# A recommendation tower on one core: the second tile's pairwise products move to the layers' PSUM banks, and three groups of row transposes move ahead of products

### What is the reference?

```python
# 2048 rows of a batch, 27 tables of 128-wide fp32 rows, 16 dense values
e = jnp.stack([tbl_f[ids[:, f]] for f in range(27)], axis=1)     # (2048, 27, 128)
interactions = jnp.einsum('bnd,bmd->bnm', e, e)                  # 27x27 products of each batch row
i, j = jnp.triu_indices(27, k=1)
z = interactions[:, i, j]                                        # (2048, 351)
h = jnp.concatenate([z, dense_ctx], axis=1)                      # (2048, 367)
h = jnp.maximum(h @ W_top1 + b_top1, 0.0)                        # 512
h = jnp.maximum(h @ W_top2 + b_top2, 0.0)                        # 256
y = h @ W_top3                                                   # 1
```

### What does the change do?

The eight banks are the same in number. The second tile's products are written to the two banks that the layers use (`lm`, of which `mb` is now a view); the packed inputs of both tiles are transposed into `gb` instead of `mb`. The second tile's products no longer wait for VectorE's turn of the first tile's (`s_zt`), but for the copy of the previous pair's result out of `mb[1]` (`s_y`), and that wait goes from `transpose_inputs`. The last three groups of row transposes of a pair (tile 1, groups 2, 3, 4) each come earlier in TensorE's order.

```diff
         tb = [bank(f"tb{i}") for i in range(2)]
+        xb = [bank(f"xb{i}") for i in range(2)]
+
         gb = bank("gb", 2)
-        xb = [bank(f"xb{i}") for i in range(2)]
-        mb = [bank(f"mb{i}") for i in range(2)]
+
+        lm = bank("lm", 2)
+        mb = [lm[:, 0:512], lm[:, 512:1024]]
...
-                dve.transpose(zrow[:, :, 0:GP], gb[:, :].rearrange("p (g c) -> p c g", c=GP)[:, 0:NF, :]).then_inc(s_zt, 1)
+                products = (gb, lm)[s][:, :].rearrange("p (g c) -> p c g", c=GP)
+                dve.transpose(zrow[:, :, 0:GP], products[:, 0:NF, :]).then_inc(s_zt, 1)
...
-                act.activation(h0[:, :, s * P:s * P + P], mb[s][:, 0:KC * P].rearrange("p (c b) -> p c b", c=KC),
-                               ACT.Copy).then_inc(s_hf, 1)
+                act.activation(h0[:, :, s * P:s * P + P],
+                               gb[:, 512 * s:512 * s + KC * P].rearrange("p (c b) -> p c b", c=KC), ACT.Copy).then_inc(s_hf, 1)
...
-                        pe.wait_ge(s_zt, p * 2 + 1)
+                        pe.wait_ge(s_y, p + 1)
...
-                        ins = pe.matmul(gb[GP * q:GP * q + GP, GP * g:GP * g + NF], emb[s][:, at:at + GP],
+                        ins = pe.matmul((gb, lm)[s][GP * q:GP * q + GP, GP * g:GP * g + NF], emb[s][:, at:at + GP],
...
-                if s == 1:
-
-                    pe.wait_ge(s_y, p + 1)
                 for c in range(KC):
-                    ins = pe.transpose(mb[s][:, c * P:c * P + P], zin[s][:, c * P:c * P + P], ident[:, :])
+                    at = 512 * s + c * P
+                    ins = pe.transpose(gb[:, at:at + P], zin[s][:, c * P:c * P + P], ident[:, :])
...
                     lookup(p, 0)
+                transpose_rows(p - 1, 1, 2)
                 gram_products(p - 1, 0, 0)
-                transpose_rows(p - 1, 1, 2)
+                transpose_rows(p - 1, 1, 3)
                 with pe.If(more):
                     lookup(p, 1)
+                transpose_rows(p - 1, 1, 4)
                 gram_products(p - 1, 0, 1)
-                transpose_rows(p - 1, 1, 3)
-                transpose_rows(p - 1, 1, 4)
                 with pe.If(more):
                     lookup(p, 2)
                 gram_products(p - 1, 1, 0)
```

### What did one profiled run look like?

How to read it: one execution, slowest core, us unless ns; L and a number is a source line. 1 busy time by engine, 2 the same in 40 slices (tenths; PEclk the granted TensorE clock), 3 DMA queues, 4 the chain that set the end, 5 groups by cost and what they waited for, 6 DMA issues and landing times.

```text
span 376.7 us, 15088 instructions
## 1 busy us (share of the span) xinstructions
PE 347.8 (92%) x6339; PEld 323.7 (86%) x6339; DVE 255.5 (68%) x760; ACT 166.5 (44%) x216; POOL 263.1 (70%) x282
## 2 busy tenths in 40 slices
PE   8577874999999999999999999999999999999876
PEld 8567874999989998899989998899989999899776
DVE  3999983397769756793868756793768756792121
ACT  3375620465228442465228442465218442464332
POOL 5777777777777777777777777777777777777000
PEclk9789998699999999999999999999999999999999
DMA  6996349232222323232222323132222223221000
GB/s 162 243 231 153 80 106 243 53 87 59 60 81 59 84 51 91 52 89 54 68 76 57 86 50 91 50 85 57 59 81 61 82 56 87 53 55 51 14 0 3
DMA packets 26824, 30.68 MB, mean 81 GB/s; under 512 B 10053, under 2 KB 20805, under 8 KB 26810
## 3 DMA queue, kind: packets, MB, share of 16 engines
q0 software_dynamic: 8768, 17.97, 18.2%
q1 hardware_dynamic: 6554, 7.80, 8.4%
q10 hardware_dynamic: 11488, 4.72, 5.5%
HBM read 30.46 MB, written 0.01 MB: 81 GB/s over the span
## 4 chain that ended last, share of the span: by engine, by line
PE 84%; POOL 7%; issue 6%; DMA 2%; ACT 1%; DVE 0%; POOLq 0%
PE xb L537 41%; PE gb L560 14%; PE mb L581 10%; PE tb L545 9%; PE mb L590 6%; POOL rows L261 6%; PE mb L572 1%; DMA rows<-tbl,idx 1%; PE xb L667 1%; PE mb L600 1%; DMA idx<-ids 1%; PE mb L693 1%; POOL h L270 1%; ACT emb L384 0%; PE tb L667 0%
## 5 line engine op out<-in xcount | busy, mean ns | idle before, releaser
L261 POOL DMA_INDIRECT rows<-tbl,idx x272 | 260.3, 957 | 84.9 <-issue 80.5
L310 DVE TENSOR_SCALAR onehot<-idb,rown 125x256 fp32r<-125x256 uint16 x694 | 213.6, 380 | 71.1 <-PE xb L537 70.8
L537 PE MATMUL xb<-onehot,tab 125*128 125x256 f32 x1388 | 188.4, 291 | 0.0
L537 PEld LDWEIGHTS xb<-onehot,tab 125*128 125x128 f32 x1388 | 175.1, 196 | 1.0 <-DVE onehot L310 0.2
L384 ACT ACTIVATE emb<-tb 128x384 f32<-128x384 f32 (+1 forms) x80 | 85.3, 1091 | 52.4 <-PE tb L545 52.4
L376 ACT ACTIVATE emb<-xb 128x512 f32<-128x512 f32 (+1 forms) x47 | 49.2, 1047 | 73.7 <-PE gb L560 38.4
L560 PE MATMUL gb<-emb 128*32 128x27 f32 x4096 | 53.9, 196 | 12.6 <-issue 6.9
L560 PEld LDWEIGHTS gb<-emb 128*32 128x32 f32 x4096 | 45.0, 109 | 22.4 <-issue 16.8
L545 PE MATMUL tb<-ident,rows 128*128 128x128 f32 x272 | 44.8, 286 | 10.2 <-DMA rows<-tbl,idx 8.6
L545 PEld LDWEIGHTS tb<-ident,rows 128*128 128x128 f32 x272 | 32.3, 145 | 15.2 <-DMA rows<-tbl,idx 11.3
L581 PE MATMUL mb<-h,w1s 128*128 128x256 f32 x168 | 38.6, 379 | 0.0
(11 more groups left out here) (48 smaller groups left out, 72.5 us busy)
## 6 DMA issues: line engine op xcount, KB each, us to landing
idb<-ids_h ACTq DMA_DIRECT2D x14, 320.0 KB, 6.6
rows<-tbl,idx POOLq DMA_INDIRECT x272
raw<-tbl SPq DMA_DIRECT2D x4, 448.0 KB
raw<-tbl SPq DMA_DIRECT2D x3, 560.0 KB
h<-tbl SPq DMA_DIRECT2D x2, 448.0 KB
h<-tbl SPq DMA_DIRECT2D x1, 560.0 KB
w1s<-w SPq DMA_DIRECT2D x1, 512.0 KB
w2s<-w SPq DMA_DIRECT2D x1, 512.0 KB, 6.0
```

The source lines that it names most:

```text
L261: pool.indirect_dma_start(out=rows[s][:, j, :], out_offset=None, in_=tables[f][:, :], in_offset=bass.IndirectOffsetOnAxis(ap=idx[s][:, f:f ...
L310: ins = dve.tensor_scalar(onehot[slot][:, i, :], idb[0:KR, f, :], rown[:, tcol[KT[f]] + t:tcol[KT[f]] + t + 1], None, ALU.is_equal)
L537: ins = pe.matmul(dst, tab[f][:, part, t, :], onehot[slot][:, i, :], start=(t == 0 and part == 0), stop=(t == KT[f] - 1 and part == PARTS ...
```

### How long did it take before?

| what | value |
|---|---|
| time, median of three | 375.41 us |
| the profiled execution | 378.54 us, its span 376.7 us |
| PE (matmul) busy | 347.8 us, 92% of the span |
| VectorE / ScalarE / GpSimd busy | 255.5 / 166.5 / 263.1 us |
| stretch 140 to 176 us | PE busy 35.42 of 36.00 us |
| stretch 340 to 377 us | PE busy 30.12 of 37.00 us |
| chain that ended last | PE 84%, POOL 7%, issue 6% |
| groups on that chain | `xb` L537 41%, `gb` L560 14%, `mb` L581 10%, `tb` L545 9% |

### What happened to the run time?

New time over old: 1.0062, so slower.

The changed kernel takes 379.35 us (median of 15 runs, 375.74 to 381.11); the kernel before, over 15 runs, 376.99 us (375.11 to 380.34; the 375.41 us above was the median of its first three). The ratio is 1.0062, 95% interval 1.0038 to 1.0086. In a later series it was 1.0071 (1.0044 to 1.0099). So the change costs about 0.6 to 0.7%, some 2.5 us, where a gain of 1.9 us was forecast. The first traced executions hide this: 378.24 us with a span of 376.4 us after, 378.54 us with 376.7 us before.

A forecast was written before the change was run, and what follows sets the result against it. TensorE was taken to bound the loop. Seven of eight steps should keep their length and the last step's second-tile products start 1.9 us earlier, so 375.4 - 1.9 = 373.5 us, between 372.3 and 375.3 us.

The forecast's parts named there:

- the last step gets 1.9 us shorter: Last step: first transposed group fills the first gap, so the second tile's products start near 356.95 us, not 358.84.
- the other seven steps keep their length: Loop's other seven steps: no change in length, as matmuls and transposes are the same in number and shape.
- a transposed group which comes earlier might wait for its rows: Slower side: earlier transposes wait for gathered rows, by some 4 us, ending near 377.5 us; slower by over 2%: 0.03.
- the stall of 4.88 us in the products of the first step could get longer: Slower side, loop's first step: new order lengthens such stalls, by some 4 us, near 377.5 us; slower by over 2%: 0.03.

### Why was the prediction wrong: the order asked for rows that hadn't landed, and the middle steps did grow?

**What the kernel lost, and where.** The change made the kernel 0.6 to 0.7% slower (1.0062 and 1.0071, intervals above 1.0038), not 0.5% faster. The main cause is a wait for gathered rows in the loop's first step. GpSimd issues the last gathers for the second tile of the first pair until 47.1 us (group 3) and 50.9 us (group 4). The new order has TensorE transpose group 3 at 48.8 us and group 4 a lookup later; before, both came behind the second products, at 54.8 us in the trace. TensorE sits idle for 3.0 us in both traces of the change, and the lookup behind the wait runs in 3.5 to 3.8 us instead of 2.16 us. The traces alone don't prove it, since the kernel before idles there too, 6.9 us in sum with nothing to wait for, and has a lookup of 3.5 us. The runs do: with the wait for four of the six gathers' rows cut, and the gathers, their queue and all other work left in place, the changed kernel went from 379.84 to 376.72 us (from 1.0071 to 0.9945 of the kernel before); the same cut in the kernel before gave 377.09 against 377.32 us (1.0013, interval 0.9983 to 1.0042). What remains of the stalls then, 4.8 us at one place, is no part of the change's cost: the kernel before has it too.

By the medians the parts add up roughly: 1.7 us less in the last step, 1.7 us more in the middle ones and some 3 us for the wait make 3 us, where 2.4 to 2.5 us were measured. Of the 5.9 us between the forecast 373.5 us and the measured 379.35 us, 1.6 us is no fault of the mechanism: the kernel before has a median of 376.99 us over 15 runs, and not 375.41.

On the clock: in the stretch from 47 to 75 us the mean granted clock is 0.76 in both traces of the change, 0.82 in both of the kernel before, and 0.88 with the wait cut; the two levels are 1.2 and 2.4 GHz, and from 100 to 350 us, where TensorE hardly waits, the granted clock is 1.00 in each. Over 12 runs of each, the clock of the whole execution is 0.972 for the change and 0.982 with the wait cut (0.981 before). The Trainium skill, "TensorE: Matmul & The Clock Gate", section "HAM oscillation — how this bites in real kernels", describes a kernel whose waits for DMAs send the engine back to half rate, so that the work behind each wait starts slow. The first trace of the change agrees, with 3.76 us for 16 matmuls that take 2.16 us at full rate.

**Step by step.**

- *That the last step gets 1.9 us shorter, because the first group's copy no longer waits for the first products.* Right, with 1.74 us: 3.59 us instead of 5.33 us from first products to the second tile's. The two halves need each other: the order without the banks got 0.84 us of it, since TensorE then waits 1.18 us for VectorE's turn of the first tile's products; the banks without the order got 0.1 us.
- *That the other seven steps keep their length, the matmuls being the same in number and shape.* This is the step that failed, twice. The first step waits for rows, as told above. And steps 2 to 7 are 1.7 us longer in sum, 0.3 us each, without any wait in the timeline: cut at the same places they take 254.92 against 253.15 us, with the banks alone 253.17 us, with the order alone 255.06 us, and with one of the three transposed groups put back 253.87 us. So the new order costs there, and not the place where the products are written. That already eats the 1.74 us: from the second step to the end, both kernels need 277.1 us.
- *That a transposed group which comes earlier might wait for its rows, named as the way to the other side, at 377.5 us.* The mechanism is what happened, and of about the size that was named for it (some 4 us, against 3.1 us by the medians). It was set aside without a look at when the last gathers are issued, a row of GpSimd in the same trace. The earlier place matters in one step of eight, for no later step in either trace of the change shows a wait for rows; the forecast reasoned from a middle step and left the first one out.
- *That the stall of 4.88 us in the products of the first step could get longer.* It split instead: 1.75 and 1.29 us in one trace of the change, 2.90 and 1.47 us in the other. With the banks alone it is 4.66 us, in a second trace of the kernel before 4.92 us. It moves with the order and doesn't grow.

**What stays open.** Why a middle step is 0.3 us longer was located and not explained: the first tile's second 128 products take 2.01 us from their start to the next row's instead of 1.77 us, but nothing that the profile names ends later. What stands behind them doesn't decide it: with the last group of transposes put back behind them they still took 2.02 us. Nor is the order all that can lengthen the middle: in the trace of the kernel before with the wait cut the second step began at 96.05 us instead of 99.60 us, and the middle was 1.4 us longer, with waits for rows in two steps. And the changed kernel with the wait cut is 0.55% faster than the kernel before by the ratio, but 0.6 us or 0.16% by the medians (376.72 and 377.32 us); the traces' sum from the second step on gives 0. Whether there is a gain left to explain isn't settled. With the old order some traced executions were the slowest of their series (380.30 us, the slowest of 12, for the banks alone; 379.24 us, the slowest of 10, for the kernel before without two gathers), so a pair of traces alone showed no difference.

### What carries over to other kernels?

An order that is free in the middle of a loop has to be checked against its first pass, where the producers run just ahead: put the time at which each moved instruction will ask beside the time at which its input is issued, here 48.8 us against 47.1 us plus the landing. A wait of 3 us there wasn't all: the lookup behind it took 1.3 to 1.6 us more, as the engine's clock fell with it. And a change that frees one resource (the banks) and one that reorders work should be timed apart: here the first was free and made the second's gain whole, while the second carried all the cost.

### What did the runs show of the hardware?

- In its first pass through the loop, TensorE stalls inside its densest stretches of small matmuls with nothing to wait for: 2.00 and 4.88 us before, 1.91 and 4.92 us in a second trace of it, at the same matmuls (behind 73 of 128, and behind 175 of 256) each time. With the order changed, the stalls stand behind 47 and 175 of the second tile's 256. Later passes have no such stall in their products. That code arrives late fits this, and no run here isolates it. Between the two stalls of the new order lie 128 products with their weight loads, 256 instructions. The Trainium skill, "Runtime: NRT & Kernel Launch", section "Instruction fetch mechanics", says that code comes in blocks of 256 instructions while the engine runs, mostly hidden by the pace of issue; these 256 instructions take 1.3 to 1.8 us here. If the stalls are this, it isn't hidden in the first pass, up to 4.9 us at once.
- The same 128 products take 1.29 us in the last step and 1.83 us in the middle steps, at a granted clock of 1.00 in the middle stretch; so in the middle steps their pace isn't set by the array.
- Parts of the kernel repeat to 0.1 us from execution to execution (253.15, 253.21, 253.17 and 253.19 us for the middle in four kernels with the old order), while the part up to the second step ranged from 96.05 to 102.36 us. An effect of 0.5% could be placed by cutting the traces into such parts, but its size had to come from many runs.
